# Segment sums of a state-space stage: one fp32 pass replaced by two fp32r passes over rates in two parts, with new engine orders

## The edit

The rates are rounded to fp32r on ScalarE (`a_hi`), and VectorE takes the rest (`a_lo`). ScalarE masks the high part, with one instruction per head, and GpSimd masks the low part in one instruction as it masked the whole before. The triangle is copied to an fp32r tile once (`after_r`). The segment sums become two fp32r passes per bank, high and low, summed in the bank. The two masked tiles lie in memory of the weights `w1`, which the stage doesn't use. The order of each engine's list for a step is new, with the product for the scores and the small sums (`sums`) moved ahead on TensorE and `state_update` behind the output projection. To free semaphores for it, the counts of two pairs of steps (`m_stats` with `m_mv`, `m_bmul` with `m_bc`) are merged, and waits on them are renumbered; those lines aren't shown. The wait for `m_L` ahead of the transpose of tile w is inside `transpose_h`.

```diff
         h_shift = sb("h_shift", [P, QW])
+        after_r = sb("after_r", [P, P], F32R)
+        a_hi = sb("a_hi", [P, NH], F32R)
+        a_lo = sb("a_lo", [P, NH])
         out_stats = sb("out_stats", [P, QW, 6])
...
         kT_flat = kT[:].rearrange("p c s t -> p (c s t)")
-        a_tri = kT_flat[:, 0:NH * P]
+        a_tri, a_tri_lo = [a[:, 0, 0:NH * P] for a in w1]
         decay = kT_flat[:, NH * P:2 * NH * P]
...
-                def transpose_h(w, slot, half):
+                def transpose_h(w, slot, half, m):
                     pe.wait_ge(S["m_hn"], START + half)
                     pe.wait_ge(S["m_hT_hi"], START + w)
+                    if live(m):
+                        pe.wait_ge(S["m_L"], START + m + 1)
                     for k in range(KT):
...
                 def transpose_bc(x, slot):
-                    pe.wait_ge(S["m_bc"], START + x + 1)
+                    pe.wait_ge(S["m_bc"], START + 2 * x + 2)
                     pe.wait_ge(S["m_scT"], START + x)
...
                         ins = nc.tensor.matmul(TP[1][:, 3 * P + n * NH:3 * P + (n + 1) * NH], left, a_[s], start=True, stop=True)
                     ins.then_inc(S["m_misc"], 1)
-                def segment_sums(x, heads_in):
+                def segment_sums(x, w):
+                    pe.wait_ge(S["m_a_hi"], START + 2 * x + 2)
                     pe.wait_ge(S["m_atri"], START + x + 1)
-                    pe.wait_ge(S["m_hT_hi"], START + heads_in)
+                    pe.wait_ge(S["m_hT_hi"], START + w)
                     for n in range(2):
-                        ins = nc.tensor.matmul(SC[n][:], after, a_tri[:, n * 4 * P:(n + 1) * 4 * P], start=True, stop=True)
+                        for part, a in enumerate((a_tri, a_tri_lo)):
+                            ins = nc.tensor.matmul(SC[n][:], after_r[:], a[:, n * 4 * P:(n + 1) * 4 * P], start=part == 0, stop=part == 1)
                     ins.then_inc(S["m_d"], 1)
                 def transpose_y(m):
...
                     m = 4 * q + j
                     x, y, w = m + 1, m + 2, m + 3
-                    if live(m):
-                        state_out(m)
                     if live(x):
                         project_x(x, (j + 1) % QW)
                     if live(m):
+                        state_out(m)
                         transpose_y(m - 1)
                         weighted_sum(m)
                     if live(x):
                         transpose_bc(x, (j + 1) % QW)
                         project_z(x, (j + 1) % QW)
+                        sums(x, (j + 1) % 2)
                     if live(m):
-                        state_update(m, j)
                         pe.wait_ge(S["m_t2"], START + m + 1)
                     if live(y):
                         project_bcdt(y, (j + 2) % QW)
...
                         segment_sums(x, w)
                     if live(m):
                         out_project(m - 1)
-                    if live(x):
-                        sums(x, (j + 1) % 2)
-                        pe.wait_ge(S["m_L"], START + x + 1)
+                        state_update(m, j)
                     if live(w):
-                        transpose_h(w, (j + 3) % QW, 2 * q + (2, 3, 3, 4)[j])
+                        transpose_h(w, (j + 3) % QW, 2 * q + (2, 3, 3, 4)[j], x)
                 for j in (1, 2, 3):
                     step(-1, j)
...
                     A(w_out[0][:, c, :], w_out_raw[:, c, :], ACT.Copy, scale=small[:, RMSW + c:RMSW + c + 1])
+                A(after_r[:], after, ACT.Copy)
                 A(small[:, NEGA:NEGA + NH], small[:, NEGA:NEGA + NH], ACT.Exp).then_inc(S["m_par_done"], 1)
...
+                def rate_high(x, s):
+
+                    act.wait_ge(S["m_a"], START + x + 1)
+                    act.wait_ge(S["m_a_hi"], START + 2 * x)
+                    act.wait_ge(S["m_a_lo"], START + x)
+                    A(a_hi[:], a_[s], ACT.Copy).then_inc(S["m_a_hi"], 1)
+
+                def masked_high(x):
+
+                    act.wait_ge(S["m_a_hi"], START + 2 * x + 1)
+                    act.wait_ge(S["m_d"], START + x)
+                    for h in range(NH):
+                        ins = A(a_tri[:, h * P:(h + 1) * P], tri, ACT.Copy, scale=a_hi[:, h:h + 1].bitcast(F32))
+                    ins.then_inc(S["m_a_hi"], 1)
+
                 def square(m):
...
                         gate_x(x)
+                    if live(m):
+                        yT_high(m - 1)
                     if j == 0:
...
                     if j == 2:
                         act.wait_ge(S["m_hT_psum"], START + (4 * q + 4 if live(q) else 0))
                         input_norms(q + 1, 1)
-                    if live(m):
-                        yT_high(m - 1)
+                    if live(x):
+                        rate_high(x, (j + 1) % 2)
+                        masked_high(x)
                     if live(y):
                         bc_gate(y)
+                    if live(x):
+                        sums_out(x, (j + 1) % 2)
+                    if live(y):
                         dt_magnitude(y)
                         dt_exp(y)
                     if live(x):
                         decays(x, (j + 1) % 2)
+                    if live(w):
+                        h_part(w, mhf, None)
+                    if live(x):
+                        gate_z(x)
                     if live(m):
                         square(m)
-                    if live(x):
-                        sums_out(x, (j + 1) % 2)
-                        gate_z(x)
                     if live(w):
-                        h_part(w, mhf, None)
                         h_part(w, mh[0][:, (j + 3) % QW], "m_hT_hi")
                 input_norms(0, 0)
...
                     dve.wait_ge(S["m_bcT_psum"], START + x + 1)
+                    dve.wait_ge(S["m_yo"], START + x)
                     V_.tensor_copy(bcT, TP[1][0:D_STATE, 0:2 * P]).then_inc(S["m_bcT"], 1)
...
                 dve.wait_ge(S["m_par_done"], START + 2)
+                def rate_low(x, s):
+
+                    dve.wait_ge(S["m_a_hi"], START + 2 * x + 1)
+                    dve.wait_ge(S["m_atri"], START + x)
+                    T(a_lo[:], a_[s], a_hi[:].bitcast(F32), ALU.subtract).then_inc(S["m_a_lo"], 1)
+
                 def state_part(m, s):
...
                         state_part(m, j % 2)
                     if live(x):
                         bcT_out(x)
+                        rate_low(x, (j + 1) % 2)
+                        gate_x(x)
                     if live(m):
                         inner_part(m)
                         yT_low(m - 1)
                     if j == 3:
                         input_stats(q + 2)
-                    if live(x):
-                        gate_x(x)
                     if live(y):
                         dt_in(y)
                         bc_in(y)
                     if live(x):
+                        cb_out(x)
                         dt_x(x, (j + 1) % 2)
                     if live(y):
                         dt_sum(y)
                     if live(m):
                         gated(m)
-                    if live(y):
-                        dt_inverse(y)
+                    if live(x):
+                        weights(x)
                     if live(m):
-                        state_next(m)
                         if j == 1:
                             out_norms(q + 1)
                         output(m - 1, (j + 3) % QW, q, j)
                     if live(y):
+                        dt_inverse(y)
+                    if live(m):
+                        out_stat(m - 1, (j + 3) % QW)
+                    if live(y):
                         dt_ratio(y)
+                    if live(m):
+                        state_next(m)
+                    if live(y):
                         dt_square(y)
+                    if live(x):
+                        gate_z(x)
+                    if live(y):
                         dt_top(y)
-                    if live(x):
-                        cb_out(x)
-                    if live(y):
                         dt_horner(y, 3)
-                    if live(x):
-                        weights(x)
-                    if live(y):
+                        bc_products(y, slot, q + (2 if j >= 2 else 1))
                         dt_horner(y, 2)
+                        bc_sum(y, slot)
+                        dt_horner(y, 1)
                         dt_clip(y)
-                        dt_horner(y, 1)
                     if live(m):
                         mean_square(m)
                     if live(y):
                         dt_horner(y, 0)
-                        bc_products(y, slot, q + (2 if j >= 2 else 1))
+                    if live(m) and j == 0:
+                        out_mean(q + 1)
+                    if live(y):
                         dt_log(y)
-                        bc_sum(y, slot)
-                        dt_out(y, ys)
                     if live(w):
```

(52 more changed lines are left out.)

## What the kernel has to compute

```python
def _segsum(a):
    T = a.shape[-1]
    cs = jnp.cumsum(a, axis=-1)
    d = cs[..., :, None] - cs[..., None, :]
    mask = jnp.tril(jnp.ones((T, T), bool))
    return jnp.where(mask, d, -jnp.inf)
...
z = zxbcdt[..., :D_INNER]                                     # 512 wide
xs = silu(zxbcdt[..., D_INNER:2 * D_INNER])                   # 8 heads of 64
Bc, Cc = ...                                                  # 32 wide each, silu, rope
dt = softplus(zxbcdt[..., -NHEADS:] + dt_bias)
A = -exp(A_log)
Xc = xh * dt;  a = dt * A                                     # the rates, one per row and head
Lmat = exp(_segsum(a))
scores = einsum('bcln,bcsn->bcls', Ck, Bk)
Yd = einsum('bhcls,bcshp->bclhp', scores[:, None] * Lmat, Xc)
# states carried from chunk to chunk give Yo
y = (Yd + Yo) + xh * D;  y = y * silu(z)
y = y * rsqrt(mean(y * y) + 1e-06) * rms_w
return x + y @ W_out
```

## Baseline

| what | value |
|---|---|
| median of three runs | 3239.09 us (3238.17 to 3242.04) |
| the profiled execution | 3242.5 us, span 3240.7 us |
| TensorE busy over the span | 2986.9 us, 92% |
| VectorE busy | 2405.0 us, 74% |
| ScalarE busy | 2231.3 us, 69% |
| GpSimd busy | 1881.0 us, 58% |
| mean granted TensorE clock | 0.974 of full speed |

### One profiled run, no edit

One profiled execution on the slowest core, in us unless ns is written; L12 is line 12 of the kernel. 1 busy time (PEld: TensorE's weight loads), 2 busy tenths in 40 slices (PEclk: granted clock), 3 DMA queues, 4 the chain that ended last, 5 costly groups with the idle time before them and its releaser, 6 DMA issues.

```text
span 3240.7 us, 75444 instructions
## 1 busy us (share of the span) xinstructions
PE 2986.9 (92%) x22928; PEld 2578.0 (80%) x22928; DVE 2405.0 (74%) x7440; ACT 2231.3 (69%) x5268; POOL 1881.0 (58%) x2028
## 2 busy tenths in 40 slices
PE   1899999999999999949999959999999999999998
PEld 1788888888888888836666647888888888888887
DVE  3777777777777777638989867777777777777774
ACT  1577777777777777634444437777777777777774
POOL 1556666656566666635656645666666556666665
PEclk9999999999999999979999979999999999999999
DMA  6201111101111111111111131111111111111111
GB/s 191 69 27 36 36 36 39 40 28 36 36 36 36 36 39 42 37 58 36 34 47 36 43 129 44 40 36 36 36 36 36 36 36 36 36 36 36 36 36 46
DMA packets 182267, 143.64 MB, mean 44 GB/s; under 512 B 27571, under 2 KB 178886, under 8 KB 182214
## 3 DMA queue, kind: packets, MB, share of 16 engines
q1 hardware_dynamic: 175824, 142.19, 14.0%
q10 hardware_dynamic: 6390, 0.81, 0.2%
HBM read 88.41 MB, written 46.14 MB: 42 GB/s over the span
## 4 chain that ended last, share of the span: by engine, by line
PE 74%; DVE 8%; ACT 7%; issue 6%; DMA 2%; SPq 1%; POOL 1%; DVEq 0%; ACTq 0%; POOLq 0%; PEldq 0%
PE QK L501 15%; PE TP L501 9%; PE SC L501 8%; PE OB L667 8%; PE VB L501 6%; PE OB L501 5%; PE SC L635 4%; PE SC L643 3%; PE TP L635 3%; PE TP L643 3%; ACT pT L989 2%; PE SC L778 1%; ACT gl L962 1%; DVE o_sb L1379 1%; ACT probs L982 1%
## 5 line engine op out<-in xcount | busy, mean ns | idle before, releaser
L982 ACT ACTIVATE probs<-probs,neg_maxima 128x256 f32<-128x256 f32 x1024 | 506.8, 497 | 39.2 <-DVE neg_maxima L1329 37.7
L1841 POOL TENSOR_TENSOR gg_lo<-gf,gg_hi 128x256 fp32r<-128x256 f32 x320 | 235.3, 735 | 313.5 <-ACT gg_hi L969 312.2
L1304 DVE SCALAR_TENSOR_TENSOR gf<-SC,small,gl 128x256 f32<-128x256 f32 x256 | 117.9, 478 | 289.5 <-ACT gl L962 288.2
L501 PE MATMUL SC<-hT_hi,w_hi 128*128 128x256 f32 x1024 | 292.7, 286 | 5.8 <-DVE hT_lo L1296 5.8
L501 PE MATMUL SC<-hT_hi,w_lo 128*128 128x256 f32 x1024 | 286.6, 280 | 0.0
L501 PE MATMUL SC<-hT_lo,w_hi 128*128 128x256 f32 x1024 | 286.5, 280 | 0.0
L667 PE MATMUL OB<-pT,V 128*64 128x128 f32 x4096 | 253.2, 277 | 24.4 <-ACT pT L989 24.4
L1807 POOL TENSOR_TENSOR inv_norm<-sq_sums_clipped,halfpow 128x8 f32<-128x8 f32 x130 | 214.8, 1652 | 100.4 <-DVE sq_sums_clipped L1261 98.2
L942 ACT ACTIVATE V<-TP 128x512 f32<-128x512 f32 x130 | 77.7, 598 | 274.2 <-PE TP L501 274.2
L667 PEld LDWEIGHTS OB<-pT,V 128*64 128x64 f32 x4096 | 222.3, 137 | 48.7 <-ACT pT L989 40.7
L969 ACT ACTIVATE gg_hi<-gf 128x256 fp32r<-128x256 f32 (+1 forms) x384 | 158.3, 412 | 103.5 <-DVE gf L1304 103.5
(11 more groups left out here) (271 smaller groups left out, 10788.9 us busy)
## 6 DMA issues: line engine op xcount, KB each, us to landing
u_in<-u_dram SPq DMA_DIRECT2D x136, 128.0 KB, 2.1
u_dram<-x SPq DMA_DIRECT2D x64, 256.0 KB, 2.1
u_shift<-u_dram SPq DMA_DIRECT2D x136, 64.0 KB, 2.4
rope_raw<-in_rope SPq DMA_DIRECT2D x136, 64.0 KB, 2.1
xres<-in_x SPq DMA_DIRECT2D x32, 256.0 KB, 2.6
mid<-xres SPq DMA_DIRECT2D x32, 256.0 KB, 2.2
xres<-mid SPq DMA_DIRECT2D x32, 256.0 KB, 2.6
out<-xres SPq DMA_DIRECT2D x32, 256.0 KB, 2.1
```

What stands on the lines that cost most here:

```text
L501: ins = nc.tensor.matmul(out, left[a], right[c], start=(first and n == 0), stop=(last and n == 2))
L982: ins = nc.scalar.activation(probs[:, hp, hh, :], probs[:, hp, hh, :], ACT.Exp, bias=neg_maxima[:, h:h + 1], scale=-1.0, accum_out=rowsum[ ...
L1841: G.tensor_tensor(gg[1][:, c, :], gf[:, c % 2, :], gg[0][:, c, :].bitcast(F32), ALU.subtract).then_inc(S["gg_ready"], 1)
```

## A guess before measuring

TensorE was taken to set the state-space stage's pace, with VectorE reaching the same 12.0 us floor. Handovers would leave steps of 12.6 to 12.7 us, gaining 0.6 to 0.7 us each, about 20 us over 32: 3219 us, range 3206 to 3233.

## Timing with the edit

The kernel now needs 1.4% more time.

The changed kernel takes 3285.37 us, the median of four runs (3284.75 to 3288.75), against 3240.01 us (3238.17 to 3242.04) for the kernel before: a ratio of 1.0145 with a 95% interval of 1.0132 to 1.0158. It is slower by 45 us, where 20 us faster was forecast.

The account below looks back on a forecast made before the run.

Parts of the forecast that it names:

- TensorE has about 1.0 us less work per step: State-space stage segment sums: four fp32r passes take about 0.96 us instead of 1.96 us, 32 us over 32 steps.
- The other engines have room for what is added: Per step: ScalarE's eight masks at most 3.8 us, GpSimd's mask unchanged at 1.9 us, VectorE about 0.17 us more.
- TensorE and VectorE, both near 12 us per step, would settle at 12.6 to 12.7 us: State-space step: equal 12.0 us floors, missed through in-order handovers; a gain of 0.6 to 0.7 us per step.
- The way to the other side: Longer rate chain and early exponentials wait delay VectorE, then TensorE's next-step transposes: 0.3 us more per step, 3249 us; slower: 0.06.

## Review

### Why the prediction was wrong

The main cause of the outcome is TensorE's granted clock. Over 31 of the stage's steps, the time lost to the lower of the clock's two levels, 1.2 and 2.4 GHz, is estimated as their length times the share of full speed that was not granted. The changed kernel (mean clock 0.86) loses 66.4 us so, where the kernel before (0.97) loses 12.8 us; it waits 26.0 us more, and works 30.3 us less. These add up to the 49.3 us by which the stage is longer. That the clock is a cause was shown by giving TensorE more to do: with twelve passes whose results nobody reads put into its wait once in four steps, the clock went from 0.86 of full speed back to 0.97, and the kernel from 3285.4 to 3252.9 us, although it does more. What set the clock falling has two parts that the runs show apart: less work on TensorE alone costs about 30 us of clock, and waits come both from the new orders (32.2 us with the old arithmetic, against 8.7 us before) and from the longer chain of rates and the masks (27.2 us with the old orders).

Point by point:

- TensorE has about 1.0 us less work per step, 32 us in all: right. The four fp32r passes take 1.0 us where the fp32 ones took 1.96 us, and by the account the work at full speed fell by 30.3 us over 31 steps. (The step before took 13.7 us, 425.3 over 31, and not the 13.3 us that the prediction had; that shifts both engines' floors alike and hardly touches the gain.)
- The other engines have room for what is added: right as a sum, wrong for what it does. ScalarE's masks took 2.4 us per step, less than the 3.8 us allowed, and its busy share of the stage is 59%. But the chain from rates to rounded rates, rest, masks and product stands in four in-order lists. With the orders of before and the new arithmetic the kernel took 3285.1 us; with the same count of TensorE passes and no chain, 3236.8 us. So the chain and the masks (with GpSimd's mask one place later) cost 48 us there, 24 us of it as waits and 34 us by the clock, less 6 us of other work, by the account of the profiled executions (27.2 against 3.7, 75.8 against 42.3 and 371.0 against 377.2 us; sum 51).
- TensorE and VectorE, both near 12 us per step, would settle at 12.6 to 12.7 us: this is the step that failed. It took TensorE's time as 12.0 us of work plus 0.6 to 0.7 us of handovers, at the clock seen before. The changed kernel's step took 15.3 us: 12.0 us of work, 1.1 us of waits, and 2.1 us lost to the clock, for which the sum had no term beyond the 0.4 us per step that the kernel before loses. The clock is the larger miss, and it moves against the saving. With TensorE's work cut by the same 1.0 us per step, no chain and no new order, the kernel took 3236.8 us against 3237.7 us: 27 us less work, 5 us less waiting, 30 us more lost to the clock. VectorE's floor was not the main thing in the way. With nearly 1 us per step taken from VectorE as well, the gain was 8 us (3230.3 us); in its profiled execution, one of the longer ones at 3238.5 us, the shortest step of each four went from 11.8 to 12.7 us once the clock had begun to fall in every step.
- The way to the other side, that the chain of rates and the early wait for the exponentials hold up VectorE and through it TensorE, for 3249 us, at a chance of 0.06: the direction was right and the size was not. The longest new wait was of another kind, for the sum of the state, which the new order puts behind the norms, the output and its statistics (2.8 us once in four steps). The waits alone, 26.0 us, less the work saved, 30.3 us, would have left the time about as it was, so the forecast gain was gone by them already; the 53.6 us of clock made the loss.
- The new orders are no remedy and no sole culprit. With the old arithmetic, one fp32 product per bank over one mask, they took 3291.1 us. In the changed kernel, moving the sum of the state ahead again removed its wait, put 36 us of other waits in its place, and gave 3280.8 us.

The Trainium skill, in "TensorE: Matmul & The Clock Gate", section "A second HAM failure mode: psum-queue depth-cycling", tells of a kernel in which short idle times between groups of matmuls make the clock swing between its levels, and in which throughput is lost to falling and recovering between the groups. The trace agrees for the changed kernel: waits of 1 to 3 us, falls of up to 17 us, 66.4 us lost. The same page, in "What's actually happening", says that the lower level is the default and activity releases it. No run here contradicts that, but the kernel with less TensorE work alone shows that the clock of an engine with 3.7 us of idle time in 423 us still falls, to a mean of 0.90.

What stays open is why the clock falls there, once in most steps, with next to no wait ahead of it. In the kernel before and in those with less TensorE work, less VectorE work, and less of both, all 75 falls start within 1.5 us behind the start of the product with the state, which ends a run of small products: the scores (32 rows), the small sums (8 columns), two transposes of the input, and the product with the state (32 rows). That these let the clock fall was not tried apart, and not every step that has them falls. In three of these kernels the falls come evenly, 54.6, 27.3 and 13.65 us apart, one to four, two or one of the steps; that the steps settle to the pace of the falls, so that a saving is taken back, fits this and was not tested either. Also open is which of the longer chain and the masks costs more, and the part of VectorE's waits that follows from a slow TensorE rather than causing it, since the two feed each other.

### What to carry to other kernels

A TensorE that is 98% busy is not proof that its work sets the time: read the granted clock of the stage, make the account of idle time, clock and work, and count a saving on TensorE only if the clock stays up. Where it has waits of 1 to 3 us, a change that adds more can lose more to the clock than to the waits (here 53.6 us against 26.0 us, with the saved work's part in it), and passes that nobody reads, put into such a wait, are a quick test of how much of the time that is; here some 30 of the 45 us went (15.4 us were left over the kernel before on the same chip). A piece of work moved to an engine with room is not free if it puts one more link between engines that work in order: here eight masks on a ScalarE that was 48% busy, with the longer chain that they stand in, cost more than the 30 us that they were to save.

### What the runs showed of the hardware

- In the changed kernel one wait of 2.8 us was followed by 17 us at 0.53 of full speed, with TensorE busy for all of them.
- The clock can fall in a TensorE that never waits: 100% busy, granted 0.88, over 54.71 us of the kernel with less TensorE and less VectorE work.
- The falls can lock to the loop: in that kernel one to each step, 13.65 us apart, always just behind the start of the same product; in the kernel before one to four steps, 54.6 us apart.
- Four steps took about 54.6 us in the kernel before, with less TensorE work, with less VectorE work and with less of both, though the work at full speed of the 31 steps ranges from 403.8 to 372.4 us; the clock made up most of the difference, with 12.8 to 46.2 us lost. These are the profiled executions; in the run with less of both it was 8 us over the median. There, two of the four steps took 12.5 and 11.8 us at full clock and 14.0 and 12.7 us once it fell in each.
